# Causal layer: the mask moves from a PE product into VectorE's row-maximum operation

## The chip, the cores and the metric

The kernel runs on one NeuronCore of one Trainium2 chip. The metric is device time in microseconds (us) of one execution; a median of three runs is given, and one further execution was recorded by the hardware profiler. Engines: PE (TensorE; PEld is its weight load), DVE (VectorE), ACT (ScalarE), POOL (GpSimd), SP (SyncE, which here only issues transfers).

## The reference

A vision tower on 16 images of 245 tokens with 192 features: patch embedding, two layers with attention under a local mask and an MLP, one layer of causal attention (12 heads of 16 features), and a quantised feed-forward block. The change touches only the causal attention:

```python
w = jnp.einsum('bhqd,bhkd->bhqk', q, k)
band = jnp.tril(jnp.ones((L, L), jnp.float32))
w = w * band + NEG * (1.0 - band)
w = jax.nn.softmax(w, axis=-1)
```

## The kernel before

Everything up to the feed-forward block lives in `tower`. Each engine's program is written out by hand, with semaphores; nothing is scheduled by a planner. The phases follow each other: patches, attention of layer 0, MLP, attention of layer 1, MLP, attention of layer `DEPTH` (the causal one), feed-forward.

An attention phase runs over *steps* n = -1 to 16. In step n each engine works on several images at once. PE walks through twelve *slots*, one for each head. In a slot it issues the products of probabilities and values of an earlier head (`attend`), the score product of image n that feeds the exponentials (`prob_product`, line 1181) and the score product of image n+1 that feeds the row maxima (`max_product`, line 1151). Between slots stand fixed pieces: the q, k, v products of image n+2 (`qk`) behind slots 0 to 2, the value products around slot 4, two small transposes of the row maxima (`max_turn`, line 1165, behind slot 4 for heads 8 to 11 of image n, and behind slot 8 for heads 0 to 7 of image n+1), and the turns and projections of other images. In the causal layer each score product is opened by a product of an identity with a mask (`diagonal`, line 1085): 256 columns that put 0 or -1e30 on the two diagonal blocks, and onto which the two score products add.

DVE has the same slots. `maxima` (lines 839 to 843) waits for PE's score product and reduces it: in the causal layer by two reductions, 128 columns for the first block of queries and 245 for the second. The scores lie in two PSUM banks in turn, so PE's product of a head waits for the maxima of the head two before (`max_done`). Between DVE's slots stand `norm_stats` (behind slot 1), `qk_low` (behind 2 and 4), `normalise` (behind 3), `max_row` (behind 4 and 9), `o_out` (behind 6), `set_max` and `v_low` (behind 7), `x_out` (behind 10) and `residual` (behind 11).

A row maximum has to travel: `set_max` scales it, PE's `max_turn` turns it, DVE's `max_row` (line 857) copies it to `offset_row`, and SP's `row_of_maxima` (line 424) sends it into a row of `qT`, where `prob_product` uses it. SP's queue runs in order; in step n it issues: the second part of `spread` of image n+1, the row of maxima for heads 8 to 11 of image n, `save` of image n+2 (lines 406 and 407, two transfers of q and k to HBM), the first part of its `spread` (line 417, six transfers back from HBM that wait for the saved data), and the row of maxima for heads 0 to 7 of image n+1. PE's `prob_product` of slot 0 of the next step waits for that last row.

Of the kernel before, what the change touches and what calls it, by code (L numbers as in the profile page):

```python
# [19 lines left out]
F32 = mybir.dt.float32  # L20
F16 = mybir.dt.float16
BF16 = mybir.dt.bfloat16
I32 = mybir.dt.int32
ALU = mybir.AluOpType
ACT = mybir.ActivationFunctionType
AX = mybir.AxisListType
# [6 lines left out]
N = SHIFTS * GRID * GRID  # L33
D = 192
HEADS = 12
HD = D // HEADS
HIDDEN = 4 * D
DEPTH = 2
P = 128
NP = 2 * P  # L40
# [76 lines left out]
def build(nc, a, out, only_tower=False):  # L117

    with ExitStack() as keep:
        h = keep.enter_context(nc.sbuf_tensor("h", [P, IMAGES, 2 * D], F32))  # L120
        ident32 = keep.enter_context(nc.sbuf_tensor("ident32", [P, P], F32))
        with ExitStack() as ctx:
            tower(nc, ctx, keep, a, h, ident32)
        if not only_tower:
            with ExitStack() as ctx:
                feed_forward(nc, ctx, keep, a, h, ident32, out)


def need(eng, sem, value):

    if not (isinstance(value, int) and value <= 0):
        eng.wait_ge(sem, value)
# [33 lines left out]
def tower(nc, ctx, keep, a, h, ident32):  # L166
    def sb(name, shape, dt):
        return ctx.enter_context(nc.sbuf_tensor(name, shape, dt))
# [4 lines left out]
    def sem(name):  # L173
        return keep.enter_context(nc.semaphore(name))
# [17 lines left out]
    lora_a = sb("lora_a", [4, 4 * D], F32)  # L192
    ident16 = sb("ident16", [P, P], F16)
    identb = sb("identb", [P, P], BF16)
    causal_max = sb("causal_max", [P, NP], BF16)
    causal_prob = sb("causal_prob", [P, NP], BF16)


# [22 lines left out]
    row_max = [sb(f"row_max{i}", [P, 2, HEADS], F32) for i in range(2)]  # L221
# [39 lines left out]
    dve_passed = sem("dve_passed")  # L261
# [16 lines left out]
    max_done = sem("max_done")  # L278
# [39 lines left out]
    def count(stages_before, per, image, done):  # L318

        return (IMAGES * stages_before + image) * per + done  # L320
# [4 lines left out]
    def mask_staging():  # L325

        place = hid[0][:, :, :].rearrange("p c n -> p (c n)")
        return [("causal_max", place[:, 0:NP], causal_max), ("causal_prob", place[:, NP:2 * NP], causal_prob)]
# [370 lines left out]
    def _(dve):  # L699
# [6 lines left out]
        def constants():  # L706
            dve.wait_ge(row_hi, 3)
            for i in range(3):
                dve.scalar_tensor_tensor(row_bias[i][32:33, :], row_raw[0:1, i, :], WS, row_bias[i][0:1, :],  # L709
                                         ALU.mult, ALU.subtract).then_inc(row_lo, 1)  # L710
            dve.wait_ge(const_in, 16 * CONSTS)

            dve.wait_ge(zeroed, 1)
            for i in range(2 * DEPTH):
                dve.tensor_copy(bias_lhs[:, i, :, C], ln_cols[:, 2 * i + 1, :])
            dve.tensor_scalar(q_scale[:, :], q_scale[:, :], float(HD) ** -0.5, None, ALU.mult).then_inc(prep_dve, 1)
            dve.tensor_copy(ident16[:, :], ident32[:, :])
            for _, src, dst in mask_staging():
                dve.tensor_copy(dst[:, :], src)
            dve.tensor_copy(identb[:, :], ident32[:, :]).then_inc(consts_cast, 1)  # L720
            dve.wait_ge(prep_dve, 1)

# [42 lines left out]
        patch_low(0, 0)  # L765
        steps = prepare(0, 1)
        constants()
        patch_low(1, 1)
        for n in range(1, PEEL):
# [36 lines left out]
        def attention(l, following):  # L806
# [28 lines left out]
            def maxima(m, b, hd):  # L835
                dve.wait_ge(max_mm, count(l, HEADS, m, hd + 1))
                scores = max_scores[hd % 2]
                if l < DEPTH:
                    dve.tensor_reduce(row_max[b][:, :, hd], scores[:, 0:2 * WIDE].rearrange("p (t k) -> p t k", t=2),  # L839
                                      AX.X, ALU.max).then_inc(max_done, 1)  # L840
                else:
                    dve.tensor_reduce(row_max[b][:, 0:1, hd], scores[:, 0:P], AX.X, ALU.max)  # L842
                    dve.tensor_reduce(row_max[b][:, 1:2, hd], scores[:, P:P + N], AX.X, ALU.max).then_inc(max_done, 1)

            def set_max(m, b, g):
                lo, hi = ((0, FIRST), (FIRST, HEADS))[g]
# [21 lines left out]
            def step(n, b):  # L868
# [8 lines left out]
                def slots(*hds):  # L877
                    if has_next:
                        for hd in hds:
                            maxima(next_one, 1 - b, hd)  # L880
# [101 lines left out]
    def _(pe):  # L982
# [90 lines left out]
        def attention(l, following):  # L1073
# [5 lines left out]
            def blocks(t):  # L1079

                return t[:, :].rearrange("p (a c) -> p a c", c=NP)[:, :, 0:P]

            def diagonal(dst, mask):

                pe.matmul(blocks(dst), lhsT=identb[:, :], rhs=mask[:, :].rearrange("p (a c) -> p a c", c=P),
                          start=True, stop=True)
# [53 lines left out]
            def max_product(m, b, hd):  # L1140
                if hd == 0:
                    pe.wait_ge(qk_in[0], count(l, 6 * 16, m, 6 * 16))
                if hd == FIRST:
                    pe.wait_ge(qk_in[1], count(l, 6 * 16, m, 6 * 16))
                need(pe, max_done, count(l, HEADS, m, hd - 1))
                dst = max_scores[hd % 2]
                if l == DEPTH:
                    diagonal(dst, causal_max)
                at = 0
                for t, (k, n) in enumerate(keys):  # L1150
                    last = pe.matmul(dst[:, at:at + n], lhsT=qT[b][:, hd, t * P:(t + 1) * P], rhs=kT[b][:, hd, k:k + n],  # L1151
                                     start=(l < DEPTH), stop=True, skip_group_check=(l == DEPTH))
                    at += n
                last.then_inc(max_mm, 1)

# [64 lines left out]
            def step(n, b):  # L1220
# [8 lines left out]
                def slot(hd):  # L1229
                    if has_done and hd < LAG:  # L1230
                        attend(done, 1 - b, hd - LAG + HEADS)
                    if has_current and hd >= LAG:
                        attend(n, b, hd - LAG)
                    if has_current:
                        prob_product(n, b, hd)
                    if has_next:
                        max_product(next_one, 1 - b, hd)
# [710 lines left out]
```

## Time and profile before

| what | value |
|---|---|
| median of three runs | 1467.48 us (1461.39 to 1468.34) |
| the profiled execution, its own time | 1470.12 us |
| span of the profiled execution | 1468.3 us |
| busy over the span | PE 78%, PEld 67%, DVE 61%, ACT 57%, POOL 52% |
| mean granted clock of PE | 0.893 of full speed |

Busy time is an average over phases with different limits; the causal layer has to be read by itself. Times in the rows below are us from the start of the span unless marked ns. A row of a timeline gives the start, the time, the engine, line and operation, output and input, the count, and in brackets how long the engine had been idle and what ended that.

### The profile page before, as it was taken

The numbers are of one execution on the slowest core, as the hardware profiler recorded it, in microseconds if no ns is written. First come the engines' busy times: TensorE is split into PE (matmuls) and PEld (weight loads), VectorE is DVE, ScalarE is ACT, GpSimd is POOL, SyncE is SP. The second block draws the span as 40 slices with busy tenths as digits, with TensorE's granted clock in tenths as the row PEclk, the third lists the DMA queues.
The fourth block names the chain that finished last, engine by engine and source line by source line (L and its number), as shares of the span: only waits on it lengthen the run. The fifth ranks groups of instructions, "written<-read, shape, count | busy, mean of one in ns | idle before, by whom it ended". The sixth has DMA issues, their size and how long they took to land. (4 is left out here: it accounts for less than half of the span.)

```text
span 1468.3 us, 42772 instructions
## 1 busy us (share of the span) xinstructions
PE 1143.9 (78%) x15133; PEld 977.4 (67%) x15133; DVE 897.1 (61%) x2279; ACT 843.8 (57%) x1867; POOL 757.3 (52%) x932
## 2 busy tenths in 40 slices
PE   3776788888879996888888879987899998633660
PEld 2655677777768885677777768876788887512250
DVE  3542567777734444677777344435677777467986
ACT  2432467877744343677777533434677787542862
POOL 3332356767656551666766545533667676721030
PEclk9887789999989998999999779998999999855875
DMA  7442111221100001122122000001121222100002
GB/s 230 158 139 70 55 56 54 72 63 54 56 2 0 0 0 55 57 64 67 58 65 68 6 1 0 0 27 53 54 59 54 63 64 61 32 27 1 0 1 82
DMA packets 121009, 74.35 MB, mean 51 GB/s; under 512 B 14523, under 2 KB 117693, under 8 KB 120932
## 3 DMA queue, kind: packets, MB, share of 16 engines
q1 hardware_dynamic: 120932, 73.33, 16.8%
q8 instruction: 48, 0.79, 0.2%
q14 instruction: 29, 0.24, 0.1%
HBM read 51.09 MB, written 21.88 MB: 50 GB/s over the span
## 5 line engine op out<-in xcount | busy, mean ns | idle before, releaser
L488 POOL TENSOR_TENSOR prob_parts<-probs,prob_parts 128x352 f16<-128x352 f32 x384 | 324.1, 851 | 190.9 <-ACT prob_parts L616 190.4
L613 ACT ACTIVATE probs<-prob_scores 128x352 f32<-128x352 f32 (+1 forms) x576 | 277.1, 481 | 212.9 <-PE prob_scores L1181 208.7
L839 DVE TENSOR_REDUCE row_max<-max_scores 128x2 f32<-128x352 f32 x384 | 199.7, 521 | 157.2 <-PE max_scores L1151 156.0
L1181 PE MATMUL prob_scores<-qT,kT 128*128 128x176 f16 (+2 forms) x1152 | 187.4, 245 | 44.3 <-DMA qT<-offset_row 39.1
L491 POOL TENSOR_TENSOR prob_parts<-probs,prob_parts 128x384 f16<-128x384 f32 x192 | 173.9, 913 | 91.5 <-ACT prob_parts L619 88.9
L1151 PE MATMUL max_scores<-kT,qT 128*128 128x176 f16 (+2 forms) x1152 | 190.1, 248 | 16.2 <-DMA kT<-qk_saved 14.3
L616 ACT ACTIVATE prob_parts<-prob_scores 128x352 f16<-128x352 f32 x384 | 181.8, 473 | 0.0
L1104 PE MATMUL work<-xT,qkv_w 96*128 96x256 f16 (+1 forms) x864 | 135.3, 300 | 4.4 <-DVE xT L803 4.4
L514 POOL TENSOR_TENSOR pixel_parts<-hid,pixel_parts 128x490 f16<-128x490 f32 x96 | 113.9, 1214 | 45.9 <-DVE pixel_parts L936 45.9
L1202 PE MATMUL turn<-v,prob_parts 128*128 128x17 f16 x3168 | 123.3, 171 | 6.0 <-POOL prob_parts L488 3.0
L1202 PEld LDWEIGHTS turn<-v,prob_parts 128*128 128x128 f16 x3168 | 118.1, 96 | 14.7 <-POOL prob_parts L488 7.3
L1202 PEld LDWEIGHTS attended<-v,prob_parts 128*128 128x128 f16 x3168 | 120.1, 97 | 11.6 <-POOL prob_parts L488 6.9
L1202 PE MATMUL attended<-v,prob_parts 128*128 128x17 f16 x3168 | 124.1, 171 | 3.5 <-POOL prob_parts L488 2.4
L1151 PEld LDWEIGHTS max_scores<-kT,qT 128*128 128x128 f16 x1152 | 105.7, 100 | 24.3 <-DMA kT<-qk_saved 14.9
L1181 PEld LDWEIGHTS prob_scores<-qT,kT 128*128 128x128 f16 x1152 | 83.8, 96 | 52.5 <-ACT prob_parts L616 29.5
L1329 PE MATMUL work<-fc_w,pixel_parts 128*128 128x192 f16 x1080 | 103.2, 252 | 1.3 <-DVE h L816 1.3
L1104 PEld LDWEIGHTS work<-xT,qkv_w 96*128 96x128 f16 (+1 forms) x864 | 90.4, 107 | 19.4 <-DVE xT L803 4.9
L842 DVE TENSOR_REDUCE row_max<-max_scores 128x1 f32<-128x128 f32 x192 | 55.0, 286 | 78.2 <-PE max_scores L1151 77.1
L579 ACT ACTIVATE xn<-h,shift,rstd 128x192 f32 (+1 forms) x160 | 86.2, 562 | 27.2 <-DVE shift L795 27.2
L1031 PE MATMUL work<-patch_w,pixel_parts 128*128 128x192 f16 x576 | 63.3, 274 | 45.3 <-DVE row_bias L709 25.3
L1329 PEld LDWEIGHTS work<-fc_w,pixel_parts 128*128 128x128 f16 x1080 | 94.2, 100 | 3.4 <-DVE h L816 2.0
L619 ACT ACTIVATE prob_parts<-prob_scores 128x384 f16<-128x384 f32 x192 | 95.6, 498 | 0.0
(227 smaller groups left out, 2292.2 us busy)
## 6 DMA issues: line engine op xcount, KB each, us to landing
qk_saved<-stage_hi SPq DMA_DIRECT2D x48, 192.0 KB, 2.1
qk_saved<-stage_lo SPq DMA_DIRECT2D x48, 192.0 KB, 2.3
qT<-qk_saved SPq DMA_DIRECT2D x144, 64.0 KB, 2.4
kT<-qk_saved SPq DMA_DIRECT2D x144, 64.0 KB, 2.6
pixels<-in_pixels SPq DMA_DIRECT2D x8, 768.0 KB, 5.0
hid<-in_pixels SPq DMA_DIRECT2D x8, 768.0 KB, 6.1
qT<-qk_saved SPq DMA_DIRECT2D x144, 32.0 KB, 1.8
kT<-qk_saved SPq DMA_DIRECT2D x144, 32.0 KB, 1.8
```

What stands on the lines that cost most here:

```text
L488: pool.tensor_tensor(local_view(lo), probs[hd % PB][:, 0:2 * WIDE].rearrange("p (a c) -> p a c", a=2), local_view(hi), ALU.subtract).then_ ...
L491: pool.tensor_tensor(lo[:, 0:3 * P], probs[hd % PB][:, :], hi[:, 0:3 * P], ALU.subtract).then_inc(probs_lo, 1)
L514: pool.tensor_tensor(hid_parts[b][:, 1, 2 * g:2 * g + 2, 0:N], hid[b][:, 2 * g:2 * g + 2, 0:N], hid_parts[b][:, 0, 2 * g:2 * g + 2, 0:N], ...
L613: act.activation(probs[hd % PB][:, 0:width], scores[:, 0:width], ACT.Exp, scale=1 / SS).then_inc(exp_done, 1)
L616: act.activation(local_view(hi), scores[:, 0:2 * WIDE].rearrange("p (a c) -> p a c", a=2), ACT.Exp, scale=1 / SS).then_inc(exp_done, 1)
L619: act.activation(hi[:, 0:3 * P], scores[:, 0:3 * P], ACT.Exp, scale=1 / SS).then_inc(exp_done, 1)
L839: dve.tensor_reduce(row_max[b][:, :, hd], scores[:, 0:2 * WIDE].rearrange("p (t k) -> p t k", t=2), AX.X, ALU.max).then_inc(max_done, 1)
L1104: last = pe.matmul(dst, lhsT=qkv_w[l][0:rows, c, w, tile * P:(tile + 1) * P], rhs=xT[b][0:rows, c, x, :], start=(c == 0 and x == 0 and w = ...
L1151: last = pe.matmul(dst[:, at:at + n], lhsT=qT[b][:, hd, t * P:(t + 1) * P], rhs=kT[b][:, hd, k:k + n], start=(l < DEPTH), stop=True, skip_ ...
L1181: last = pe.matmul(dst[:, at:at + w], lhsT=kT[b][:, hd, t * P:(t + 1) * P], rhs=qT[b][:, hd, q:q + w], start=(l < DEPTH), stop=True, skip_ ...
L1202: last = pe.matmul(out[:, t, hd, :], lhsT=pr[:, x, col:col + P], rhs=v[b][:, w, kt, hd, :], start=first_part, stop=True, skip_group_check= ...
L1329: pe.matmul(dst, lhsT=hid_parts[b][:, x, c, t * P:(t + 1) * P], rhs=fc2_w[l][:, c, w, :], start=(c == 0 and x == 0 and w == 0), stop=False)
```

## The change

`diagonal(dst, causal_max)` is taken out of `max_product`, so PE's products for the row maxima carry no mask. DVE's two reductions become two operations that each read the scores from PSUM and a mask from SBUF, add them, write the sums to a new SBUF tile and put their maximum into `row_max`. That new tile exists twice; a wait on the maxima of the head two before, with a semaphore increment behind it, stands ahead of each head's pair. The mask in SBUF grows from 256 to 384 columns, with zeros in the middle, and is prepared by three operations at the start where there was one. `prob_product` and its mask stay as they are, and so do the local layers.

```diff
-    causal_max = sb("causal_max", [P, NP], BF16)
+    causal_max = sb("causal_max", [P, P + NP], BF16)
+    masked = [sb(f"masked{i}", [P, P + N], F32) for i in range(2)]
...
-            for _, src, dst in mask_staging():
-                dve.tensor_copy(dst[:, :], src)
+            dve.memset(causal_max[:, P:2 * P], 0.0)
+            dve.tensor_copy(causal_max[:, 0:P], mask_staging()[0][1][:, 0:P])
+            dve.tensor_copy(causal_max[:, 2 * P:3 * P], mask_staging()[0][1][:, P:2 * P])
+            dve.tensor_copy(causal_prob[:, :], mask_staging()[1][1])
...
-                    dve.tensor_reduce(row_max[b][:, 0:1, hd], scores[:, 0:P], AX.X, ALU.max)
-                    dve.tensor_reduce(row_max[b][:, 1:2, hd], scores[:, P:P + N], AX.X, ALU.max).then_inc(max_done, 1)
+                    need(dve, max_done, count(l, HEADS, m, hd - 1))
+                    dve.sem_inc(dve_passed, 1)
+                    for t, lo, hi in ((0, 0, P), (1, P, P + N)):
+                        last = dve.tensor_tensor_reduce(masked[hd % 2][:, lo:hi], scores[:, lo:hi], causal_max[:, lo:hi], 1.0,
+                                                        -3.0e38, ALU.add, ALU.max, row_max[b][:, t:t + 1, hd])
+                    last.then_inc(max_done, 1)
...
-                if l == DEPTH:
-                    diagonal(dst, causal_max)
...
-                                     start=(l < DEPTH), stop=True, skip_group_check=(l == DEPTH))
+                                     start=True, stop=True)
```

## Rows read from the trace of the kernel before

**Rows 1.** Stretches: length, busy us (instructions) by engine, granted clock, DMA share, GB/s.

```profile
1005.89:1065.08 59.19, 51.02 (x686) 43.74 (x687) 36.14 (x118) 38.05 (x92) 34.55 (x42) 0.91 0.18 52
1065.08:1229.72 164.64, 150.95 (x2321) 135.75 (x2321) 125.85 (x411) 128.70 (x310) 117.48 (x141) 1.00 0.20 60
...
249.05:264.64 15.59, 13.43 (x244) 11.99 (x245) 11.88 (x30) 12.21 (x31) 10.89 (x15) 1.00 0.22 64
```

**Rows 2.** Waits from 1065 to 1229.7: total us, times, longest us.

```profile
PE prob_scores L1085 <- DMA qT<-offset_row: 5.9, 9, 0.8
```

**Rows 3.** Timeline of PE over one step of the causal layer.

```profile
1097.99 0.28 PE L1085 MATMUL prob_scores<-causal_prob,identb 128*128 128x256 bf16 x1 [0.59 <-DMA qT<-offset_row]
...
1102.58 0.27 PE L1085 MATMUL max_scores<-causal_max,identb 128*128 128x256 bf16 x1
1102.69 0.32 PE L1151 MATMUL max_scores<-kT,qT 128*128 128x128 f16 x2
...
1104.61 0.22 PE L1165 MATMUL attended<-ident,offset 128*8 128x128 f16 x1 [0.33 <-DVE o L864]
...
1109.54 0.22 PE L1165 MATMUL attended<-ident,offset 128*16 128x128 f16 x1 [0.30 <-DVE offset L849]
...
1114.43 0.28 PE L1085 MATMUL prob_scores<-causal_prob,identb 128*128 128x256 bf16 x1 [0.60 <-DMA qT<-offset_row]
```

**Rows 4.** Timeline of DVE in the first half of that step.

```profile
1100.18 0.29 DVE L842 TENSOR_REDUCE row_max<-max_scores 128x1 f32<-128x128 f32 x1 [0.82 <-PE max_scores L1151]
...
1101.47 0.25 DVE L789 BATCH_NORM_AGGREGATE moments<-stats 128x2 f32<-128x6 f32 x2 [0.15 <-DVE stats L784]
...
1103.05 0.29 DVE L842 TENSOR_REDUCE row_max<-max_scores 128x1 f32<-128x128 f32 x1 [0.49 <-PE max_scores L1151]
1103.26 0.40 DVE L843 TENSOR_REDUCE row_max<-max_scores 128x1 f32<-128x245 f32 x1
1103.58 0.30 DVE L862 RECIPROCAL recip<-attended 128x24 f32<-128x24 f32 x1
1103.91 0.56 DVE L864 TENSOR_TENSOR o<-attended,recip 128x384 f32<-128x384 f32 x1
1104.38 0.28 DVE L842 TENSOR_REDUCE row_max<-max_scores 128x1 f32<-128x128 f32 x1
...
1104.90 0.68 DVE L825 TENSOR_TENSOR stage_lo<-work,stage_hi 128x512 f16<-128x512 f32 x1
1105.50 0.20 DVE L857 COPY offset_row<-attended 8x128 f16<-8x128 f16 x1
```

**Rows 5.** Timeline of SP's transfers in the second half of that step.

```profile
1105.73 0.67 SPq L424 DMA_DIRECT2D qT<-offset_row  x1
1106.74 0.39 SPq L406 DMA_DIRECT2D qk_saved<-stage_hi  x1
1107.18 0.48 SPq L407 DMA_DIRECT2D qk_saved<-stage_lo  x1
1109.53 1.27 SPq L417 DMA_DIRECT2D qT<-qk_saved  x3
...
1112.34 0.53 SPq L424 DMA_DIRECT2D qT<-offset_row  x1
```

**Rows 6.** Timeline of DVE at the start of the kernel.

```profile
25.17 0.37 DVE L715 COPY bias_lhs<-ln_cols 96x2 f32<-96x2 f32 x4
25.45 0.16 DVE L716 TENSOR_SCALAR q_scale<-q_scale 97x2 f32<-97x2 f32 x1
```

**Rows 7.** Timeline of PE: slot 0 of a step of a local layer.

```profile
249.05 0.32 PE L1181 MATMUL prob_scores<-qT,kT 128*128 128x176 f16 x2 [1.15 <-DMA qT<-offset_row]
```

**Rows 8.** Timeline of PE: slot 0 of an early step of the causal layer.

```profile
1026.81 0.39 PE L1085 MATMUL prob_scores<-causal_prob,identb 128*128 128x256 bf16 x1 [2.65 <-DMA qT<-offset_row]
```

**Rows 9.** Stretches, as in Rows 1: slots 0 and 1 of an early and of a later step.

```profile
1026.81:1031.20 4.39, 4.39 (x42) 3.50 (x43) 1.30 (x5) 1.85 (x5) 0.94 (x2) 0.62 0.16 45
1114.43:1117.31 2.88, 2.88 (x42) 2.64 (x43) 2.06 (x7) 1.75 (x5) 1.74 (x2) 1.00 0.22 64
```

## The prediction

> **What bounds the kernel now.** I read the stretches first, to separate the causal layer from the rest. From slot 0 of step 3 to slot 0 of step 13 there are 10 equal steps in 164.64 us: 16.46 us a step at full clock, PE busy for 150.95 us, DVE for 125.85 us [rows 1]. PE looks like the bound, and a PE that loses twelve mask products a step ought to run faster. The list of waits says otherwise: the largest wait of PE's matmuls in this stretch is for the transfer of the row of maxima, 9 times, 5.9 us [rows 2]. So I followed one step round, from slot 0 to slot 0.
>
> It closes into a ring of three parts. Part one is PE: the transfer lands, slot 0 starts at 1097.99, and PE runs through slots 0 to 3; DVE starts the maxima of slot 3 at 1103.05, having been idle for 0.49 us for them: 5.06 us [rows 3, 4]. Part two is DVE without a gap: maxima 3, the reciprocal and product of `normalise`, maxima 4, `qk_low`, and at 1105.50 the copy of the first row of maxima; SP starts to send it at 1105.73: 2.68 us [rows 4, 5]. Part three is SP, in order: that row, the two saves, 1.87 us from the end of the second save (1107.66) until the spread that waits for it, the six spreads, the second row at 1112.34, and its landing, upon which slot 0 of the next step starts at 1114.43: 8.70 us [rows 3, 5]. 5.06 + 2.68 + 8.70 = 16.44 us. Over the rest of the step PE is ahead of the ring: it comes to slot 0 0.60 us early [rows 3].
>
> The reader should take from this that only mask products ahead of DVE's maxima 3 shorten the step, that is four of twelve, and that DVE's maxima 3 and 4 lie on the ring with their whole length.
>
> **What goes from PE.** Slot 3's mask product starts at 1102.58 and the score product behind it at 1102.69: 0.11 us each [rows 3]. Slots 0 to 3 give 4 x 0.11 = 0.44 us a step. The other eight give nothing: in slots 4 to 11 PE reaches the two `max_turn` early as it is and stands there for DVE (0.33 and 0.30 us), and at slot 0 for the transfer (0.60 us) [rows 3]; whatever it gains there becomes longer waiting at the same places. If that cover failed it would be worth 8 x 0.11 = 0.88 us a step, but SP's 8.70 us don't move.
>
> **What DVE gets.** The reductions cost, from start to start, 0.21 us for 128 columns (1103.05 to 1103.26) and 0.32 us for 245 (to 1103.58) [rows 4]. No row shows an operation that adds and reduces. Nearest are tensor-tensor operations that read PSUM and SBUF: 384 columns with f32 output go from start to start in 0.47 us (1103.91 to 1104.38), 512 in 0.60 us (1104.90 to 1105.50) [rows 4]. The 128 columns between cost 0.13 us, so 128 would cost 0.47 - 2 x 0.13 = 0.21 us and 245 0.33 us: as much as the reductions. The stream itself I therefore take as no dearer.
>
> Two things come on top. First, the maximum has to leave the engine. Below, this costs nothing, if the same pass writes it. Or it is a small instruction of its own behind each of the two passes. Small copies stand 0.07 us apart, 4 from 25.17 to 25.45 us, with 0.16 us as the time of one small operation [rows 6]. I take 0.08 us, near the spacing, since consecutive DVE rows overlap (1103.26 + 0.40 ends after 1103.58) [rows 4]: 0.16 us a head. Above, each operation may have to end before its maximum can be read. The reciprocal and the product that waits for it show the price of that: 1103.58 + 0.30 to 1103.91, 0.03 us after its end [rows 4]. A head would then take 0.29 + 0.40 + 2 x 0.03 + 2 x 0.07 = 0.89 us in place of 0.53, so 0.36 us more. Call the addition d: 0 to 0.36, taken 0.16.
>
> The Trainium skill, page VectorE: DVE Perf Modes, section "Two Vector instructions with no wait between them", says that an operation which also writes out its accumulator is two instructions; no row here shows one. Its page Vector Engine (DVE) Microarchitecture Reference, section 5.2, gives some 75 ns for each instruction beside its columns, which our reductions bear out (0.21 us less 128 columns); by it d would be 0.15, and the step would come out within 0.04 us of the sum below.
>
> Second, the new wait with its semaphore increment. The maxima that it waits for are two heads old and done. Behind a running DVE operation I count it at nothing: the operation's 0.2 to 0.6 us cover it. Where DVE stands idle for PE, as ahead of maxima 3, it is in the way: `norm_stats` has the same pair and leaves 0.15 us of idle time, against 0.03 us at the reciprocal [rows 4], so 0.12 us. Queued behind it are the two passes and all of part two; SP's row waits for them.
>
> **The sum for a step.** PE's two products up to maxima 1 bring that 0.22 us forward. From maxima 1 to maxima 3 DVE has 0.49 us of slack and does two heads meanwhile, PE gains another 0.22. So maxima 3 start at -0.22 + max(-0.22, -0.49 + 2d), plus 0.12 for the semaphore. Behind that come maxima 3 and 4 with 2d. With d = 0.16: -0.22 - 0.17 + 0.12 + 0.32 = +0.05 us. Gain and price cancel. Sixteen images make at most 16 such steps: +0.8 us. In early steps slots 0 and 1 run below full clock, at a mean of 0.62 of it [rows 9], so that the products taken out there are up to twice as long: two slots in two steps, 4 x 0.11 = 0.4 us more gain. The three preparations in place of one lie among DVE's constants at 25 us; two more operations, at most 0.2 us once even if nothing covers them, and left out.
>
> In all +0.4 us on 1470.12 us of the profiled execution (span 1468.3). That execution stood 2.6 us above the median; on the median the same +0.4 us makes 1467.9, so **1468 us**.
>
> **Rivals.** What a measurement can tell from no change is about 0.5%, or 7.3 us: 0.46 us a step.
>
> *The maximum has to wait for its pass to end* (slower). d = 0.36: -0.22 + 0.23 + 0.12 + 0.72 = +0.85 us a step, 16 x 0.85 = 13.6, 1481 us. It decides from d = 0.27, where -0.22 + 0.05 + 0.12 + 0.54 = +0.49. It also fills DVE: 12 x 0.36 = 4.3 us against 16.46 - 12.59 = 3.9 us free in a step [rows 1]. For it speaks that the one dependent pair in the rows doesn't overlap; against it that all independent neighbours do.
>
> The Trainium skill, VectorE: DVE Perf Modes, section "The DRAIN you can't avoid", says that the next operation doesn't issue until the pipe is empty, which speaks for this rival. The trace agrees only in part: it shows a next operation starting 0.08 us before the end of the last (1103.66 against 1103.58).
>
> *One pass does it all and the wait is hidden* (faster). d = 0 and no 0.12: -0.44 us a step, 16 x 0.44 + 0.4 = 7.4, 1460 us. No row excludes it. Even so it only just reaches 0.5%.
>
> *PE's clock falls* (slower). PE will stand longer at slot 0: 0.60 us and at most 7 x 0.11 from slots 5 to 11, so up to 1.4 us. In an early step a wait of 2.65 us stands ahead of slots 0 and 1 at 0.62 of the clock, which take 4.39 us in place of 2.88 [rows 8, 9]. Were that so in 13 steps, 13 x 1.5 = 20 us, 1488 us. Against it: the local layers have no mask products at all, wait 1.15 us at the same place [rows 7], and keep the clock at 1.00 in a step of 15.59 us [rows 1].
>
> The change can't fail to do what it says: the products are gone from the program.
>
> **How the numbers follow.** The forecast, within 0.5%, gets 0.61. The maximum that waits gets 0.24, with d anywhere from 0.27 up; the clock 0.04; the one pass 0.08, and 0.03 for early steps that happen to close up sooner (59.19 us for three of them against 49.4 at the later pace [rows 1]). Faster 0.11, same 0.61, slower 0.28. The range goes from the one pass, 1460, to the waiting maximum, 1481. The forecast's own range is 1463 to 1474.
>
> **What would show it.** Slots 0 to 2 of PE 0.11 us shorter each; PE's wait at slot 0 up from 0.60 to about 1 us; DVE's two passes starting about 0.29 and 0.40 us apart in place of 0.21 and 0.32; `max_row` to slot 0 still 8.7 to 8.9 us; steps of 16.4 to 16.6 us. I am wrong if the passes are dearer per column than reductions, if SP's part moves, or if DVE has no idle time left.

## The result, and the profile after

The kernel after takes 1447.07 us (median of 6 runs, 1434.77 to 1450.55), the kernel before, run beside it, 1467.91: a ratio of 0.985 [0.981, 0.989]. That is 20.8 us less, where the prediction had 0.4 us more. The profiled execution of the kernel after took 1439.49 us (span 1437.7).

The stretches of the kernel after, in the columns of [rows 1]: eight steps of a local layer, whose code is unchanged, and eight of the causal layer.

```profile
241.44:362.82 121.38, 107.44 (x1953) 96.06 (x1953) 94.99 (x233) 97.77 (x248) 87.80 (x113) 1.00 0.22 65
1070.02:1198.21 128.19, 113.52 (x1761) 98.47 (x1761) 103.77 (x523) 103.73 (x248) 93.97 (x112) 1.00 0.21 62
```

A causal step takes 128.19 / 8 = 16.02 us in place of 16.46 [rows 1]. But a local step takes 121.38 / 8 = 15.17 us, where [rows 1] has 15.59. Every layer gained the same 0.4 us, though only one was edited. The sum of the prediction's terms is wrong in something that all three share.

The ring of one causal step, by its three parts. PE, timeline:

```profile
1102.09 0.28 PE L1092 MATMUL prob_scores<-causal_prob,identb 128*128 128x256 bf16 x1 [0.70 <-DMA qT<-offset_row]
...
1106.35 0.32 PE L1156 MATMUL max_scores<-kT,qT 128*128 128x128 f16 x2
1106.89 0.67 PE L1076 MATMUL work<-qkv_w,xT 96*128 96x192 f16 x6 [0.22 <-DVE stage_lo L825]
...
1107.90 0.32 PE L1156 MATMUL max_scores<-kT,qT 128*128 128x128 f16 x2
...
1118.16 0.28 PE L1092 MATMUL prob_scores<-causal_prob,identb 128*128 128x256 bf16 x1 [0.72 <-DMA qT<-offset_row]
```

DVE in the same step, timeline:

```profile
1104.24 0.29 DVE L848 CUSTOM_DVE_ANT_0 masked<-max_scores,causal_max 128x128 f32<-128x128 f32 x1 [0.64 <-PE max_scores L1156]
1104.46 0.08 DVE L848 DVE_READ_ACCUMULATOR2_ANT row_max<- 128x1 f32 x1
1104.46 0.41 DVE L848 CUSTOM_DVE_ANT_0 masked<-max_scores,causal_max 128x245 f32<-128x245 f32 x1
1104.79 0.08 DVE L848 DVE_READ_ACCUMULATOR2_ANT row_max<- 128x1 f32 x1
1104.79 0.61 DVE L787 BATCH_NORM_STATS2 stats<-h 128x6 f32 x2
1105.55 0.25 DVE L792 BATCH_NORM_AGGREGATE moments<-stats 128x2 f32<-128x6 f32 x2
1105.87 0.29 DVE L848 CUSTOM_DVE_ANT_0 masked<-max_scores,causal_max 128x128 f32<-128x128 f32 x1
...
1106.41 0.42 DVE L825 TENSOR_TENSOR stage_lo<-work,stage_hi 128x256 f16<-128x256 f32 x1
1106.89 0.29 DVE L848 CUSTOM_DVE_ANT_0 masked<-max_scores,causal_max 128x128 f32<-128x128 f32 x1
...
1107.78 0.56 DVE L871 TENSOR_TENSOR o<-attended,recip 128x384 f32<-128x384 f32 x1
1108.45 0.29 DVE L848 CUSTOM_DVE_ANT_0 masked<-max_scores,causal_max 128x128 f32<-128x128 f32 x1
```

SP's transfers that follow, timeline:

```profile
1109.83 0.66 SPq L425 DMA_DIRECT2D qT<-offset_row  x1
1110.84 0.39 SPq L407 DMA_DIRECT2D qk_saved<-stage_hi  x1
1111.28 0.48 SPq L408 DMA_DIRECT2D qk_saved<-stage_lo  x1
1113.42 1.27 SPq L418 DMA_DIRECT2D qT<-qk_saved  x3
...
1116.23 0.53 SPq L425 DMA_DIRECT2D qT<-offset_row  x1
```

Part one, slot 0 to maxima 3: 1102.09 to 1106.89, 4.80 us, 0.26 less than in [rows 3, 4]. Part two, to the first row of maxima: 1106.89 to 1109.83, 2.94 us, 0.26 more than in [rows 4, 5]. The mask's own edit cancels. Part three, to slot 0 of the next step: 1109.83 to 1118.16, 8.33 us in place of 8.70 [rows 3, 5]. SP's transfers, which the edit does not touch, brought the gain: 1.66 us pass from the end of the second save (1111.76) to the spread that waits for it, against 1.87 in [rows 5], and the second row has landed 1.93 us after its issue, against 2.09.

From the first row of maxima of a layer to its last there are 252.9, 254.3 and 261.5 us in the trace of before and 245.4, 247.0 and 256.1 in that of after. So 20.2 of the 30.6 us between the two profiled executions (1470.12 and 1439.49) lie in the three attention layers.

What can shorten a transfer that nobody edited? `causal_max` grew by 256 bytes a partition, and the two `masked` tiles take 1504 each. All tiles behind them moved by 3264 bytes. In the compiled programs `stage_hi0` starts at byte 137536 of a partition before and at 140800 after, `qT0` at 143680 and 146944, `kT0` at 155968 and 159232: 64 bytes past a multiple of 256 before, on one after. Their rows are 512 bytes long. **Theory A**: the transfers gained by these places. **Theory B**: the mask edit gained, by a way through the transfers that I don't see.

### The profile page after: what moved, and what is told of

Same layout as the page of the kernel before. It is cut to its first block and busy times, and to the rows that moved or that the text cites. A ratio compares the mean times of both kernels' runs of the same rounds, so it can differ in the third digit from the quotient of the medians.

```text
span 1437.7 us, 42978 instructions
## 1 busy us (share of the span) xinstructions
PE 1116.4 (78%) x14941; PEld 948.4 (66%) x14941; DVE 901.8 (63%) x2665; ACT 845.1 (59%) x1867; POOL 756.7 (53%) x932
## 5 line engine op out<-in xcount | busy, mean ns | idle before, releaser
L1156 PE MATMUL max_scores<-kT,qT 128*128 128x176 f16 (+2 forms) x1152 | 188.3, 246 | 21.8 <-DMA kT<-qk_saved 18.4
L848 DVE CUSTOM_DVE_ANT_0 masked<-max_scores,causal_max 128x128 f32<-128x128 f32 (+1 forms) x384 | 119.4, 348 | 66.3 <-PE max_scores L1156 62.8
L1111 PE MATMUL work<-xT,qkv_w 96*128 96x256 f16 (+1 forms) x864 | 129.1, 290 | 4.4 <-DVE xT L806 4.4
L1156 PEld LDWEIGHTS max_scores<-kT,qT 128*128 128x128 f16 x1152 | 96.2, 99 | 31.2 <-DMA kT<-qk_saved 19.0
L1111 PEld LDWEIGHTS work<-xT,qkv_w 96*128 96x128 f16 (+1 forms) x864 | 87.1, 104 | 16.9 <-DVE xT L806 5.0
```

The costliest lines, as they stand in the source:

```text
L848: last = dve.tensor_tensor_reduce(masked[hd % 2][:, lo:hi], scores[:, lo:hi], causal_max[:, lo:hi], 1.0, -3.0e38, ALU.add, ALU.max, row_ma ...
L1111: last = pe.matmul(dst, lhsT=qkv_w[l][0:rows, c, w, tile * P:(tile + 1) * P], rhs=xT[b][0:rows, c, x, :], start=(c == 0 and x == 0 and w = ...
```

## The experiments

Parts one, two and three in the table are medians over eight steps, read from the same starts as above (PE's slot 0, DVE's maxima 3, SP's first row); a step is the length of a stretch of eight steps, divided by eight. The ratio is against the kernel before, run on the same chip. "Off" is where the tiles of the saves (stage) / those of the spreads (qT and kT) start in the compiled programs, in bytes past a multiple of 256; a kernel with 0 / 0 is called aligned.

| kernel | off | median us | ratio | step | one | two | three |
|---|---|---|---|---|---|---|---|
| before | 64 / 64 | 1467.91 | 1 | 16.47 | 5.06 | 2.68 | 8.74 |
| after | 0 / 0 | 1447.07 | 0.985 [0.981, 0.989] | 16.02 | 4.80 | 2.94 | 8.31 |
| e1_before_moved | 0 / 0 | 1442.37 | 0.985 [0.982, 0.988] | 16.00 | 5.05 | 2.68 | 8.28 |
| e2_after_moved_back | 64 / 64 | 1467.15 | 1.003 [1.001, 1.005] | 16.51 | 4.80 | 2.93 | 8.75 |
| e3_before_192 | 0 / 0 | 1439.26 | 0.983 [0.980, 0.987] | 16.03 | 5.06 | 2.68 | 8.30 |
| e4_before_448 | 0 / 0 | 1433.45 | 0.981 [0.978, 0.984] | 16.02 | 5.06 | 2.68 | 8.29 |
| e5_stage_only | 0 / 64 | 1451.24 | 0.992 [0.988, 0.995] | 16.31 | 5.06 | 2.68 | 8.58 |
| e6_qk_only | 64 / 0 | 1447.40 | 0.990 [0.986, 0.994] | 16.22 | 5.06 | 2.68 | 8.50 |
| e16_offset_row_moved | 0 / 0 | 1440.15 | 0.984 [0.979, 0.989] | 16.01 | 5.06 | 2.68 | 8.28 |
| e12_before_64 | 128 / 128 | 1477.09 | 1.012 [1.008, 1.015] | 16.61 | 5.06 | 2.68 | 8.90 |
| e17_before_128 | 192 / 192 | 1464.60 | 1.001 [0.999, 1.003] | 16.44 | 5.06 | 2.68 | 8.72 |
| e7_no_mask_product | 0 / 0 | 1427.97 | 0.976 [0.974, 0.979] | 15.61 | 4.62 | 2.68 | 8.30 |
| e8_mask_product_0_3 | 0 / 0 | 1441.07 | 0.986 [0.982, 0.990] | 16.01 | 5.06 | 2.68 | 8.29 |
| e9_handshake | 0 / 0 | 1445.28 | 0.989 [0.984, 0.993] | 16.18 | 5.19 | 2.68 | 8.31 |
| e13_no_mask_handshake | 0 / 0 | 1438.24 | 0.984 [0.978, 0.990] | 15.80 | 4.76 | 2.77 | 8.29 |
| e10_in_place | 0 / 0 | 1439.56 | 0.985 [0.980, 0.989] | 16.04 | 4.77 | 2.99 | 8.28 |
| e11_split | 0 / 0 | 1436.35 | 0.984 [0.980, 0.988] | 15.93 | 4.73 | 2.91 | 8.30 |
| e14_after_norm_early | 0 / 0 | 1436.86 | 0.983 [0.978, 0.987] | 15.81 | 4.80 | 2.73 | 8.29 |
| e15_split_norm_early | 0 / 0 | 1432.06 | 0.979 [0.976, 0.982] | 15.68 | 4.73 | 2.68 | 8.29 |

### The place or the mask

```diff
+    pad = sb("pad", [P, 816], F32)      # e1; e3: 48 columns, e4: 112
     causal_prob = sb("causal_prob", [P, NP], BF16)
```

In e2 the same line, with 80 columns, stands in the kernel after.

> The kernel before with 3264 unused bytes a partition behind causal_max, so that stage, qT, kT and all behind them lie at the addresses of the kernel after; nothing else differs. Theory A (the gain comes from where the tiles of the transfers lie in SBUF): 1440 to 1453 us, local steps 15.2 us in place of 15.6, the wait for the row of maxima in the local layers 0.7 us in place of 1.1. Theory B (it comes from the mask): 1461 to 1470 us, local steps 15.6. If both share it, 1453 to 1461.

> The kernel after with 320 unused bytes a partition, so that stage, qT and kT start 320 bytes past a multiple of 512, as in the kernel before. Theory A: 1462 to 1470 us, local steps 15.6 us, causal steps 16.4 to 16.5. Theory B: 1435 to 1451 us, as the kernel after. By the prediction's sum the mask alone makes no difference that can be told.

> The kernel before with 192 unused bytes a partition, so that stage, qT and kT start on a multiple of 512 bytes, by a shift 17 times smaller than in the kernel after. Theory A, if only the place against such a multiple counts: 1440 to 1453 us, as with 3264 bytes. If the distance of the shift counts, or the mask: 1461 to 1470 us.

> The kernel before with 448 unused bytes a partition: stage, qT and kT start 256 bytes past a multiple of 512. If a multiple of 256 is enough: 1440 to 1453 us, as with 192 bytes. If their rows of 512 bytes have to start on a multiple of 512: 1458 to 1470 us. By Theory B 1461 to 1470 us.

Nothing but 3264 unused bytes gives the kernel before the time of the kernel after, in local and causal layers alike. Its stretches, local and causal:

```profile
238.92:360.36 121.44, 107.42 (x1952) 96.06 (x1953) 95.06 (x233) 97.77 (x248) 87.86 (x113) 1.00 0.22 65
1075.70:1203.72 128.02, 120.74 (x1856) 108.58 (x1857) 100.46 (x329) 102.92 (x249) 94.22 (x113) 1.00 0.21 62
```

And 320 bytes take the whole gain from the kernel after (e2):

```profile
249.44:374.95 125.51, 107.40 (x1952) 96.05 (x1952) 95.84 (x233) 97.69 (x248) 87.80 (x113) 1.00 0.22 63
1101.87:1233.95 132.08, 113.43 (x1761) 98.46 (x1761) 103.73 (x521) 103.67 (x248) 93.71 (x113) 1.00 0.20 60
```

Theory B is out: e2 has the mask edit and 16.51 us a step. In e1 parts one and two are those of the kernel before to 0.01 us: no engine on the ring gained by the places, SP's part alone did. Read e1's causal row well: PE is busy for 120.74 of 128.02 us with all mask products, and the step is as long as in the kernel after, where PE is busy for 113.52. e3 shows that the distance of the move is nothing (192 bytes do as well as 3264), e4 that a multiple of 256 is enough. e3 and e4 came out somewhat faster than expected, at the same steady steps. In the profiled execution of e4, its fastest (1427.48 us), the early steps, which run below full clock in part, were shorter: in layer 0, from second row to second row, 19.1, 16.5 and 16.0 us and then 15.2, where e1 has 20.1, 17.2, 18.4 and 16.7 and then 15.2. In that of e3 they were not (19.0, 18.2, 17.9 and 17.9); why its median is lower isn't shown.

### Which transfer

```diff
 # e5: also 80 columns ahead of qT; e6: 48 columns ahead of qT alone
+    pad = sb("pad", [P, 48], F32)
     stage_hi = [sb(f"stage_hi{i}", [P, 3, NP], F16) for i in range(2)]
```

> The kernel before with unused bytes ahead of stage (192) and ahead of qT (320), so that only stage_hi and stage_lo, from which the saves read, start on a multiple of 512 bytes; qT and kT stay 320 past one. Of the 0.20 us by which the way from the first row of maxima to the second is shorter in the aligned kernel, and the 0.24 us by which the way from the second row to slot 0 is: if the reading side alone counts, 16.0 us a causal step and about 1440 us; if only the writing side counts (the spreads into qT and kT), 16.45 and 1462; if each gives its part, the first way shrinks by about 0.2 and the second not at all: 16.2 to 16.3 and about 1452.

> The counterpart: 192 unused bytes ahead of qT alone, so that qT and kT, into which the spreads write, start on a multiple of 512 bytes and stage stays 320 past one. If the writing side alone counts: 16.0 us a causal step, about 1440 us; if the reading side alone: 16.45 and 1462; if each gives its part: 16.2 to 16.25, with the second way at 1.90 us, and about 1452.

Each side gives its part, and the parts add up: 16.47 - 16.31 = 0.16 and 16.47 - 16.22 = 0.25 us, together 0.41 of 0.45. With stage alone on a multiple, the first row to the second takes 6.39 us in place of 6.59, and the second row to slot 0 stays (2.18); with qT and kT alone it is the other way round (6.59 and 1.90). The page of the kernel before lists its transfers by KB and us to landing:

```profile
qk_saved<-stage_hi SPq DMA_DIRECT2D x48, 192.0 KB, 2.1
qk_saved<-stage_lo SPq DMA_DIRECT2D x48, 192.0 KB, 2.3
qT<-qk_saved SPq DMA_DIRECT2D x144, 64.0 KB, 2.4
kT<-qk_saved SPq DMA_DIRECT2D x144, 64.0 KB, 2.6
```

The same list of e6:

```profile
qk_saved<-stage_hi SPq DMA_DIRECT2D x48, 192.0 KB, 2.1
qk_saved<-stage_lo SPq DMA_DIRECT2D x48, 192.0 KB, 2.3
qT<-qk_saved SPq DMA_DIRECT2D x144, 64.0 KB, 2.2
kT<-qk_saved SPq DMA_DIRECT2D x144, 64.0 KB, 2.2
```

The spreads into aligned rows land in 2.2 us, the saves from rows that are not take what they took. In e6 `offset_row`, from which the rows of maxima are sent, and all tiles behind it moved along with qT. e16 leaves stage, qT and kT on their multiples and moves `offset_row` and all tiles behind it by another 128 bytes:

> The aligned kernel before (192 unused bytes) with 128 more ahead of offset, so that offset_row starts on a multiple of 256 in place of 128 past one, with stage, qT and kT aligned as they were. If only qT and kT count for the way from the second row of maxima to slot 0: 1.90 us, 16.02 us a causal step. If the source of that row counts: below 1.90 or, if it was 128 that was good, up to 2.14.

The second row to slot 0 takes 1.88 us: qT and kT count; the source of the row and the tiles behind it do not. Whether qT or kT gives more was not tried.

### How far off

The line of e1 with 16 columns (e12) and 32 (e17).

> The kernel before with 64 unused bytes: stage, qT and kT start 128 bytes past a multiple of 256, in place of 64. If a row of 512 bytes off such a multiple costs the same wherever it starts (one piece more): 16.45 us a causal step and the time of the kernel before. If the cost follows the bytes between the multiple and the start: twice the 0.44 us, 16.9 us a step and about 1484 us. If only starts on a multiple of 64 but not of 128 cost: 16.02 us.

> The kernel before with 128 unused bytes: stage, qT and kT start 192 bytes past a multiple of 256 (64 in the kernel before, 128 in the run with 64 unused bytes). If the spreads' cost goes on growing with the distance past the multiple: the second row to slot 0 takes some 2.45 us (1.90, 2.14 and 2.30 at 0, 64 and 128), 16.8 us a causal step, about 1485 us. If it goes by the smaller of the two pieces cut off at the ends, 192 is as 64: 2.14 us, 16.45 us a step, about 1463 us. The saves' part, 6.59 us from the first row to the second, stays.

From the first row to the second, where the saves' landing is waited for: 6.59, 6.59 and 6.60 us at 64, 128 and 192 bytes off, 6.39 at 0. From the second row to slot 0, behind the spreads: 2.14, 2.30 and 2.13, and 1.90 at 0. The saves, which read from SBUF, cost the same at all three places off the multiple; the spreads, which write to it, cost most in the middle and as much at 192 as at 64. None of e12's three branches had that. Its time lies higher than its causal step says, and that is PE's clock. A local step of e12, and the wait at its slot 0:

```profile
243.06:260.30 17.24, 14.80 (x245) 13.01 (x245) 12.17 (x30) 12.21 (x31) 11.13 (x15) 0.90 0.20 58
```

```profile
243.06 0.32 PE L1182 MATMUL prob_scores<-qT,kT 128*128 128x176 f16 x2 [1.27 <-DMA qT<-offset_row]
```

The granted clock is 0.90 of full speed over this step (0.69 and 0.62 in its first and second 2.5 us, so partly at 1.2 GHz, and 1.00, 2.4 GHz, after 5 us), and the step takes 17.24 us. From the fifth step on the waits at slot 0 of e12's two local layers are 1.1 to 1.4 us, and behind eight of them, of 1.27 to 1.39 us, stands such a step of 17.1 to 17.4; behind the others, up to the last two steps of a layer, one of 15.6 to 15.9, so that the length of the wait alone doesn't decide. Eight steps of some 1.6 us more make 13 us; e12's median lies 14.7 us above that of the kernel before run beside it (1462.43). e2 has one such step too (17.1 us at a clock of 0.90, behind a wait of 1.29 us). In the kernel before these waits are 1.0 to 1.2 us and no such step follows. A longer wait at slot 0 and then a lower clock is the prediction's third rival, reached from the side of the transfers; what decides between a wait that is followed by it and one that isn't stays open.

### Where the mask's gain went

e7, e8, e9 and e13 start from the aligned kernel before, e10, e11, e14 and e15 from the kernel after; all are aligned. e7 leaves `diagonal(dst, causal_max)` out, e8 leaves it out for heads 4 to 11 (shortened: the flags of the products behind it follow suit):

```diff
-                if l == DEPTH:
+                if l == DEPTH and hd < 4:      # e8; e7: never
                     diagonal(dst, causal_max)
```

> The kernel before with 192 unused bytes (aligned), and without PE's mask product ahead of the score products for the maxima; DVE keeps its plain reductions, so the row maxima are taken over unmasked scores. By the prediction's ring: slot 0 to maxima 3 falls from 5.06 to 4.62 us, the rest stays, 15.6 us a causal step in place of 16.02. If PE's whole time bounds the step: 16.02 - 12 x 0.11 = 14.7 us. If another chain stands just behind the ring, more than 15.6.

> As the last, but PE keeps the mask product in slots 0 to 3 and loses it in slots 4 to 11 alone (there the row maxima are taken over unmasked scores). By the prediction's ring the eight products are worth nothing: 16.02 us a causal step, as the aligned kernel before, with slot 0 to maxima 3 at 5.06 us. If PE's whole time bounds the step: 16.02 - 8 x 0.11 = 15.1 us.

Both are as the ring has it, to 0.02 us: twelve products less give 0.42 us, eight of them nothing. PE was no bound.

e9 puts the wait and the increment (together: the handshake) ahead of plain reductions, e13 does the same to e7:

```diff
                 else:
+                    need(dve, max_done, count(l, HEADS, m, hd - 1))
+                    dve.sem_inc(dve_passed, 1)
                     dve.tensor_reduce(row_max[b][:, 0:1, hd], scores[:, 0:P], AX.X, ALU.max)
```

> The aligned kernel before (192 unused bytes), with the wait on the maxima of two heads earlier and the semaphore increment ahead of each head's two plain reductions, and nothing else of the change. By the prediction it costs 0.12 us where DVE idles for PE and nothing behind a running operation: slot 0 to maxima 3 goes from 5.06 to 5.18 us, maxima 3 to maxima 4 stays at 1.33, 16.14 us a causal step. By the trace of the kernel after (maxima 4 start 0.11 us behind the end of the operation before, not 0.08 ahead of it) it costs there too: maxima 3 to maxima 4 at 1.50 to 1.55 us, 16.3 to 16.35 us a step, and the accumulator reads cost next to nothing. If the dearer passes are what lengthens DVE's part, maxima 3 to maxima 4 stays at 1.33.

> The aligned kernel before without PE's mask product, with plain reductions over unmasked scores, and with the wait and the increment ahead of each head's pair: the kernel after but for the passes that add and write. If the handshakes alone make qk_low late, PE waits for it by about 0.2 us, slot 0 to maxima 4 is 6.3 us as in the kernel after (without them 5.95), and a causal step 16.0 us. If the dearer passes do it: slot 0 to maxima 4 stays at 5.95 to 6.1 us, 15.6 to 15.75 us a step.

e9 bears the prediction out and not my reading of the trace of after. DVE in e9, ahead of maxima 2 and of maxima 4:

```profile
1110.04 0.25 DVE L790 BATCH_NORM_AGGREGATE moments<-stats 128x2 f32<-128x6 f32 x2
1110.31 0.29 DVE L845 TENSOR_REDUCE row_max<-max_scores 128x1 f32<-128x128 f32 x1
...
1112.48 0.56 DVE L867 TENSOR_TENSOR o<-attended,recip 128x384 f32<-128x384 f32 x1
1112.96 0.28 DVE L845 TENSOR_REDUCE row_max<-max_scores 128x1 f32<-128x128 f32 x1
```

Maxima 4 start 0.48 us after `o`, as without the handshake (0.47 in [rows 4]); behind the short operations ahead of maxima 2 the handshake shows, 0.27 us from start to start in place of 0.16 (1101.47 [rows 4] to 1101.63 in the kernel before). So what holds maxima 4 back in the kernel after is not their own handshake. It is PE: its value products behind slot 3 write the bank that DVE's first `qk_low` reads. In the kernel before (maxima 2 and `qk_low` on DVE, the value products on PE):

```profile
1101.63 0.27 DVE L842 TENSOR_REDUCE row_max<-max_scores 128x1 f32<-128x128 f32 x1
...
1102.14 0.41 DVE L822 TENSOR_TENSOR stage_lo<-work,stage_hi 128x256 f16<-128x256 f32 x1
...
1102.85 0.67 PE L1069 MATMUL work<-qkv_w,xT 96*128 96x192 f16 x6
```

There `qk_low` has ended 0.30 us before these products start, and they start 0.16 us after the pair of score products ahead of them (1102.69 [rows 3]). In the kernel after they wait for it. At 1106.89 they start 0.06 us after `qk_low` has ended (1106.41 + 0.42), 0.54 us after the pair of score products ahead of them began (1106.35). In e13 that distance is 0.40: half of what maxima 4 are late comes of the handshakes and half of the passes (slot 0 to maxima 4: 6.39 us in the kernel before, 5.95 in e7, 6.17 in e13, 6.35 in the kernel after). Both outcomes that I had given for e13 were too plain.

e10 writes the sums back into the scores' bank, which takes the wait on earlier maxima away; e11 leaves DVE the mask for heads 0 to 2 and PE the others (PE's side is not shown):

```diff
 # e10
-                    need(dve, max_done, count(l, HEADS, m, hd - 1))
                     dve.sem_inc(dve_passed, 1)
-                        last = dve.tensor_tensor_reduce(masked[hd % 2][:, lo:hi], scores[:, lo:hi], ...
+                        last = dve.tensor_tensor_reduce(scores[:, lo:hi], scores[:, lo:hi], ...
 # e11
-                else:
+                elif hd >= 3:
+                    dve.tensor_reduce(row_max[b][:, 0:1, hd], scores[:, 0:P], AX.X, ALU.max)
+                    dve.tensor_reduce(row_max[b][:, 1:2, hd], scores[:, P:P + N], AX.X, ALU.max).then_inc(max_done, 1)
+                else:
                     need(dve, max_done, count(l, HEADS, m, hd - 1))
```

> The kernel after, with the sums written back into the scores' own PSUM bank, so that the wait on earlier maxima goes and the semaphore increment alone stands ahead of each pair; aligned to 256 bytes. If the increment that carries the wait for PE is what costs: 16.0 us a causal step, as the kernel after. If the second wait costs its own part: 15.8 to 15.9. Writing to PSUM in place of SBUF may change the passes themselves; then their spacing of 0.21 and 0.33 us changes.

> The kernel after with the mask divided: DVE adds it for heads 0 to 2, with the wait and the increment there alone, and PE keeps its product for heads 3 to 11, whose maxima are plain reductions. By the ring: slot 0 to maxima 3 loses three products, 5.06 - 0.33 = 4.73 us, maxima 3 to 4 goes back to 1.33 and to the row 1.34, with 6.39 and 1.90 for the transfers: 15.7 us a causal step, against 16.02 in the kernel after, about 4 to 5 us less in all: 0.982 of the kernel before. If the waits of heads 1 and 2 eat the slack of 0.49 us that DVE has before maxima 3: 15.8 to 15.9.

e10 has the step of the kernel after, but two things cancel in it. Where DVE waits for PE, the maxima start 0.46 us after PE's second score product began, in place of 0.49 in the kernel after and 0.31 in the kernel before (medians of eight steps): the wait on earlier maxima costs some 0.03 us, and 0.15 stay with the increment alone ahead of the passes. The two passes that write to PSUM take 0.59 us from start to start where those that write to SBUF take 0.55. e11 gives 0.09 us of the 0.33: maxima 3 come at 4.73 us as expected, but PE stands behind slot 3 (0.44 us between the same two starts) with no DVE mask on heads 3 and 4 at all, so that `qk_low` is late by what heads 1 and 2 cost. e14 and e15 test that by letting DVE do `norm_stats` earlier, where it idles for PE:

```diff
-                slots(0, 1)
-                if has_norm:
+                early = has_norm and l == DEPTH
+                slots(0)
+                if early:
+                    norm_stats(*image_of(far), 1 - b)
+                slots(1)
+                if has_norm and not early:
                     norm_stats(*image_of(far), 1 - b)
```

> The kernel after with DVE's norm_stats of the causal layer moved from behind slot 1 to behind slot 0, where DVE stands idle for PE, so that maxima 2 and the first qk_low come earlier; nothing else. If PE's wait for qk_low is what takes the gain back: that wait goes, slot 0 to maxima 4 falls from 6.35 to about 6.1 us, 15.75 to 15.85 us a causal step, some 3 us off the time. If the passes and handshakes behind it set the step: 16.02 us, no change.

> The same move in the kernel with the mask divided (DVE heads 0 to 2, PE 3 to 11). If PE's wait for qk_low is the cause: slot 0 to maxima 3 at 4.73 us, maxima 3 to 4 at 1.33 in place of 1.55, 15.7 us a causal step against 16.02 in the kernel after: 0.980 to 0.983 of the kernel before. If not: 15.93 us, as without the move.

Both come out as expected: 15.81 us a step in the kernel after with that move alone, 15.68 with the mask divided as well. PE in e15, behind slot 3: 0.16 us between the two starts, as in the kernel before.

```profile
1107.32 0.32 PE L1167 MATMUL max_scores<-kT,qT 128*128 128x128 f16 x2
1107.48 0.66 PE L1083 MATMUL work<-qkv_w,xT 96*128 96x192 f16 x6
```

By its steady step e15 is the fastest version that computes the whole mask, 0.34 us a step below the kernel after. By the whole time that isn't shown: its ratio, 0.979 [0.976, 0.982], just overlaps with that of the kernel after, [0.981, 0.989], and can't be told from that of e4, 0.981 [0.978, 0.984], which has PE's mask and the slower step. The early `norm_stats` was not tried in the aligned kernel before; there PE's products don't wait for `qk_low`, so that nothing is expected of it.

## Why the prediction was wrong

**The step that failed** is "SP's 8.70 us don't move". I took the durations of transfers for properties of the program text, and asked of each edit only which instructions it adds or takes away. The edit also adds tiles, and a tile moves all that are allocated behind it. SP's part of the causal step fell to 8.31 us, and a step of either local layer, through the same transfers, by 0.4 us as well. With equal places SP's part did not move: 8.28 and 8.31 us (e1 and after), 8.74 and 8.75 (before and e2). The prediction's list of what would make it wrong has "if SP's part moves"; it gave that no chance of its own, and all 11 hundredths for "faster" went to other mechanisms.

The Trainium skill, page DMA: Bandwidth & Descriptors, section "How a descriptor splits into AXI transactions", says that a descriptor's read from an address that is no multiple of 256 starts at the multiple below, so that such a row, if it is one descriptor, takes one transaction more. The runs agree for the saves, in that any start off a multiple costs 0.20 us. By the Trainium skill's count of beats in the same section a row of 512 bytes would cost more the further off it starts (an estimate from its rule: 18, 20 and 22 beats at 64, 128 and 192 bytes, against 16), which the equal 6.59, 6.59 and 6.60 us don't show. Of writes into SBUF the section says nothing; here they gave the larger half.

**The mask's own sum came out right, by luck**: +0.05 us a step forecast; with equal places +0.02 (after against e1) and +0.04 (e2 against before), and by the whole time 1.003 [1.001, 1.005] (e2). By its terms:

- The products. Slots 0 to 3 were to give 0.44 us and gave 0.44 (part one of e7); the other eight were to give nothing and gave 16.03 against 16.01 (e3, e8).
- The accumulator. It is an instruction of its own, but overlaps the next operation: two passes stand 0.55 us (1104.24 to 1104.79) where two reductions stood 0.53, so the addition d is 0.02 for 0.16 taken, near the lower bound. The rival with the dearest d is out: the second pass starts (1104.46) before the first has ended (1104.24 + 0.29). The Trainium skill's "two instructions" (VectorE: DVE Perf Modes, the section named in the prediction) are there in the rows; the 75 ns for each instruction that the prediction took from the Trainium skill, Vector Engine (DVE) Microarchitecture Reference, section 5.2, don't show in the spacing.
- The handshake. 0.12 us at maxima 3 was nearly right ahead of reductions (5.06 to 5.19 in e9); ahead of the passes it is 0.18 (0.31 to 0.49 us after PE's second score product). Behind `o` it is hidden as forecast. Behind the short operations ahead of maxima 2 it is not: 0.11 us.
- The slack. "From maxima 1 to maxima 3 DVE has 0.49 us of slack" holds for maxima 3 alone. In that stretch lies `qk_low`, for which PE's products behind slot 3 wait; it ended only 0.30 us before them. In the kernel after PE stands for it, maxima 4 come 6.35 us after slot 0, and 0.44 us of gain at slot 0 to 3 have become 0.04 there. The prediction asked what is queued behind the waiting DVE instruction, and stopped at SP.
- The clock. In e2 PE waits 1.1 to 1.3 us at slot 0 of the steady causal steps, and the granted clock stays at 1.00 (the second of its stretches above): there the third rival did not come.

With d at the measured 0.02 the prediction's formula gives -0.22 - 0.22 + 0.12 + 0.04 = -0.28 us a step. So the sum came out by two errors of opposite sign: the passes cheaper, the wait for `qk_low` not seen. The runs give the parts: from the aligned kernel before, 16.03 us, the products out make 15.61 (e7), the handshakes 15.80 (e13), the passes 16.02 (after); the earlier `norm_stats` gives 0.21 of that back (e14).

**What stays open.** Steady steps explain 0.43 us x 11 in the causal layer and 0.42 x 10 in each local one, 13 us of the 20.8. The rest lies in the early and last steps of the layers and outside them; I did not take it apart, and single executions differ there by several us. Why the spreads' cost goes by the place as it does, and why the saves' does not, isn't shown. Nor did I try whether tiles of other transfers gain by their place.

## What to carry to other kernels

An edit that adds, widens or removes a tile moves every tile allocated behind it: compare start addresses, and run the kernel before with unused bytes in the same place, before the difference is put down to the edit. When a stretch whose code is unchanged becomes faster, look for what it shares with the edited one. And when a wait is to be hidden by slack, take the slack of every operation in that stretch that another engine waits for, not only that of its end.

## What the runs showed of the hardware

- Transfers of rows of 512 bytes between SBUF and HBM depend on where the rows start in SBUF, against multiples of 256: two saves of 192 KB landed 0.20 us earlier from such a multiple than from 64, 128 or 192 bytes past one; six spreads with the row behind them 0.24 us earlier than at 64 or 192 bytes past one, 0.40 earlier than at 128.
- Where the transfers of a ring were 0.16 us slower, some steps lengthened by ten times that: in e12 eight local steps, behind waits of 1.27 to 1.39 us, ran at a mean clock of 0.90 and took 17.1 to 17.4 us; in the kernel before, with 1.15 us [rows 7], the clock stays at 1.00 and a step takes 15.59. That the longer wait is the cause is argued, not shown.
- A DVE instruction that reads out the accumulator (0.08 us) starts with the next operation and puts off that one by no more than 0.02 us (0.55 us for the pair of passes, 0.53 for two reductions).
- A wait with a semaphore increment ahead of two DVE reductions cost 0.13 us where DVE was idle for PE, 0.11 us behind an operation of 0.25 us, and nothing behind one of 0.56 us (e9).
